# Layer 0 of the later chunks some banks sooner, dense rows padded to 128, no idle matmuls in the tail, last copy in halves

**Profile.** The page is one execution under the profiler, slowest core; times in us unless marked ns, Lnnn a source line. Parts: engine busy times, 40 slices in busy tenths (PEclk is TensorE's granted clock), DMA queues, the critical chain, the costliest instruction groups (busy, mean ns, idle before and its releaser), DMA issues.

```text
span 202.1 us, 3116 instructions; the slowest of 8 cores (199.7 to 202.1 us)
## 1 busy us (share of the span) xinstructions
PE 191.4 (95%) x913; PEld 150.6 (75%) x913; DVE 143.7 (71%) x438; ACT 111.2 (55%) x359; POOL 138.3 (68%) x145
## 2 busy tenths in 40 slices
PE   4883999999999999999999999999999999999995
PEld 3872999665677777767777776777777787887994
DVE  1608975847788789878676867999999889784001
ACT  3520564552667767678576667627465585783011
POOL 1757762134777898989999999987867888982000
PEclk9999699999999999999999999999999999999999
DMA  5899600522335555330002211000000000000000
GB/s 132 215 230 287 196 2 2 188 84 74 100 101 168 191 178 162 106 96 0 2 15 73 71 51 35 11 3 0 0 0 0 3 5 0 0 0 0 3 0 0
DMA packets 6691, 14.07 MB, mean 70 GB/s; under 512 B 1918, under 2 KB 3122, under 8 KB 6674
## 3 DMA queue, kind: packets, MB, share of 16 engines
q1 hardware_dynamic: 6050, 13.49, 22.2%
q0 software_dynamic: 480, 0.12, 0.6%
q10 hardware_dynamic: 144, 0.26, 0.5%
HBM read 9.25 MB, written 0.00 MB: 46 GB/s over the span
## 4 chain that ended last, share of the span: by engine, by line
PE 85%; DVE 7%; another core or an unknown queue 3%; DMA 2%; ACT 1%; issue 1%; DVEq 0%
PE y_ps L919 18%; PE y_ps L911 17%; PE y_ps L916 17%; PE x_ps L885 11%; PE g_ps L797 5%; PE y_ps L1025 4%; PE g_ps L928 4%; DMA ids_sb<-in_ids 2%; DVE emb L654 2%; DVE scaled L643 1%; DVE acc L769 1%; PE g_ps L866 1%; DVE x_lo L722 1%; PE y_ps L858 1%
## 5 line engine op out<-in xcount | busy, mean ns | idle before, releaser
L569 ACT ACTIVATE scaled<-y_ps,x_t 128x128 f32<-128x128 f32 x292 | 83.5, 369 | 51.6 <-PE y_ps L919 47.8
L769 DVE SCALAR_TENSOR_TENSOR acc<-y_ps,x_t,acc 128x128 f32<-128x128 f32 x300 | 84.3, 343 | 15.8 <-PE y_ps L919 15.0
L467 POOL TENSOR_TENSOR scaled<-scaled 128x512 f32<-128x512 f32 x57 | 76.3, 1339 | 24.3 <-ACT scaled L569 19.8
L911 PE MATMUL y_ps<-w_hi,x_hi 128*128 128x512 f32 (+1 forms) x160 | 72.9, 455 | 0.4 <-ACT x_hi L559 0.4
L919 PE MATMUL y_ps<-w_hi,x_lo 128*128 128x512 f32 (+1 forms) x160 | 62.6, 392 | 0.4 <-DVE x_lo L722 0.4
L916 PE MATMUL y_ps<-w_lo,x_hi 128*128 128x512 f32 (+1 forms) x160 | 62.4, 390 | 0.0
L911 PEld LDWEIGHTS y_ps<-w_hi,x_hi 128*128 128x128 f32 x160 | 30.1, 188 | 12.4 <-issue 3.7
L916 PEld LDWEIGHTS y_ps<-w_lo,x_hi 128*128 128x128 f32 x160 | 30.2, 188 | 10.6 <-issue 4.1
L919 PEld LDWEIGHTS y_ps<-w_hi,x_lo 128*128 128x128 f32 x160 | 30.1, 188 | 8.2 <-DVE x_lo L722 1.7
L885 PE MATMUL x_ps<-products,w_sb 117*128 117x512 f32 (+2 forms) x70 | 29.3, 510 | 0.0
L428 POOL DMA_INDIRECT emb<-in_tbl,ids_sb x15 | 15.0, 997 | 9.7 <-DMA ids_sb<-in_ids 3.7
(11 more groups left out here) (109 smaller groups left out, 163.7 us busy)
## 6 DMA issues: line engine op xcount, KB each, us to landing
products<-l_left SPq DMA_DIRECT2D x42, 78.0 KB
w_sb<-in_w SPq DMA_DIRECT2D x3, 832.0 KB, 5.1
g_sb<-in_w SPq DMA_DIRECT2D x2, 768.0 KB
products<-l_left SPq DMA_DIRECT2D x21, 58.5 KB
wt_sb<-in_wt SPq DMA_DIRECT2D x1, 768.0 KB, 4.5
w_sb<-in_tables SPq DMA_DIRECT2D x1, 640.0 KB
w_sb<-in_tables SPq DMA_DIRECT2D x1, 512.0 KB
g_sb<-in_w SPq DMA_DIRECT2D x1, 512.0 KB
```

The lines of the kernel that those rows point to most:

```text
L467: nc.gpsimd.tensor_tensor(total, total, scaled[:, k, n, :], ALU.add).then_inc(pool_step, 1)
L569: end = nc.scalar.activation(scaled[:, g % 2, i, m * H:(m + 1) * H], y_ps[:, (NBANK * g + n) % YRING, m * H:(m + 1) * H], ACT.Copy, scale= ...
L769: nc.vector.scalar_tensor_tensor(into, y, x, into, ALU.mult, ALU.add).then_inc(stepped, 1)
L911: mm(out, hi, w1_hi[:, cols], start=True, stop=False)
```

**Old kernel.**

| What | Value |
|---|---|
| Time, median of 3 runs | 203.19 us (203.06 to 203.66) |
| The profiled execution: time, span | 203.9 us, 202.1 us (slowest of 8 cores, 199.7 to 202.1) |
| TensorE (PE) busy in the span | 191.4 us, 95% |
| VectorE (DVE), ScalarE (ACT), GpSimd (POOL) busy | 71%, 55%, 68% |
| Share of TensorE in the chain that ended last | 85% |
| TensorE's waits for `x1_lo` (L722 to L919) | 0.4 us in 2 waits, longest 0.2 |
| Granted TensorE clock, 60 to 203 us, on this core | 1.00 |
| Granted TensorE clock, 18 to 22 and 22 to 26 us | 0.83 and 0.74; TensorE busy 2.23 of the first 4 us |

**Reference program.**

```python
def _cin_layer(X0, Xi, W, b):                 # X0 [B, 39, 16]
    Wr = W.reshape(H, F0_, Fi)                # H = 128
    return jnp.einsum('hjk,bjd,bkd->bhd', Wr, X0, Xi) + b[None, :, None]

e = jnp.stack([tbl_f[ids[:, f]] for f in range(39)], axis=1)   # B = 1024, D = 16
Xi = X0 = e
for W, b in ((W0, b0), (W1, b1), (W2, b2)):   # three layers
    Xi = _cin_layer(X0, Xi, W, b)
    res.append(Xi.sum(axis=2))                # each [B, 128]
z = jnp.concatenate(res, axis=1)
h = jnp.concatenate([z, dense_ctx], axis=1)   # dense_ctx [B, 16]
h = jnp.maximum(h @ W_top1 + b_top1, 0.0)     # 400 -> 512
h = jnp.maximum(h @ W_top2 + b_top2, 0.0)     # 512 -> 256
y = h @ W_top3                                # 256 -> 1
```

**Modification.** Four things. The plan of chunks 2 to 4 (`LATER`) puts some multiplications and layer-0 matmuls one or two banks sooner, so that the last layer-0 matmul of a chunk moves from bank 6 to bank 4 of the chunk before's last group, and with it the making of `x1_hi`, `x1_lo` and the sum of `x1`. The 16 rows of the dense features and of their weights are stored and loaded as 128 rows, 112 of them zero. The two `warm` matmuls ahead of the last contraction are gone. The copy of the last contraction out of PSUM is made in two halves, and the z3 matmuls from the middle on wait for the second.

```diff
--- before.py
+++ after.py
@@ -140,9 +140,9 @@
               {(0, 1): (0,), (0, 2): (1,), (0, 3): (2,), (0, 4): (3,), (0, 5): (4,), (0, 7): (5,), (0, 8): (6,)},
               (0, 8), (0, 8), (0, 9))
 LATER = Plan({(1, 5): (LEFT,)},
-             {(0, 0): (0,), (0, 5): (1,), (1, 0): (2,), (1, 5): (3,), (2, 0): (4,), (2, 5): (5,), (3, 0): (6,)},
-             {(0, 6): (0,), (1, 0): (1,), (1, 6): (2,), (2, 0): (3,), (2, 6): (4,), (3, 0): (5,), (3, 6): (6,)},
-             (3, 6), (3, 7), (3, 9))
+             {(0, 0): (0,), (0, 5): (1,), (0, 9): (2,), (1, 4): (3,), (1, 9): (4,), (2, 4): (5,), (2, 8): (6,)},
+             {(0, 6): (0,), (1, 0): (1,), (1, 6): (2,), (2, 0): (3,), (2, 5): (4,), (2, 9): (5,), (3, 4): (6,)},
+             (3, 4), (3, 5), (3, 7))
 
 
 def due(entries, r, banks, n):
@@ -177,7 +177,7 @@
 M1, M2 = 512, 256
 C1, C2 = M1 // 128, M2 // 128
 
-WARM = (4, 2)
+WARM = 4
 
 
 W1_PIECES = ((0, 3), (3, 5), (5, 8), (8, 10))
@@ -237,8 +237,9 @@
         w1_lo = sb("w1_lo", [H, F * H], fp32r)
         w2_sb = sb("w2_sb", [H, F, H])
         wt1_sb = sb("wt1_sb", [128, 3, M1])
-        wt1d_sb = sb("wt1d_sb", [D, M1])
-        dense_sb = sb("dense_sb", [D, BT])
+
+        wt1d_sb = sb("wt1d_sb", [128, M1])
+        dense_sb = sb("dense_sb", [128, BT])
         wt2_sb = sb("wt2_sb", [128, C1, M2])
         wt3_sb = sb("wt3_sb", [128, C2])
         bias = sb("bias", [128, 5 + C1 + C2])
@@ -611,7 +612,11 @@
                 end = nc.scalar.activation(diag[:, (NT - 1) % 2, 0:F, b], x0_t[:, NT - 1, :], ACT.Copy, scale=mask[:, b:b + 1])
             end.then_inc(last_diag_made, 1)
             keep_g(NT - 2)
-            keep_g(NT - 1)
+
+            act.wait_ge(g_made, NT)
+            g_last = g_ps[:, 0:FS * SB].rearrange("k (j b) -> k j b", b=SB)
+            for j0, j1 in ((0, FS // 2), (FS // 2, FS)):
+                nc.scalar.activation(g_sb[:, j0:j1, SB * (NT - 1):], g_last[:, j0:j1, :], ACT.Copy).then_inc(g_kept, 1)
             act.wait_ge(z3_made, 1)
             nc.scalar.activation(z3[:, :], z3_ps[:, 0:BT], ACT.Identity, bias=bias[:, 3 + C1 + C2:4 + C1 + C2]).then_inc(z3_kept, 1)
             act.wait_ge(h1_made, 1)
@@ -797,7 +802,7 @@
                     mm(into[:, 0:128], h1[:, 0, :], h1[:, 0, :], start=True, stop=True)
 
             pe.wait_ge(warm_made, 1)
-            warm(WARM[0])
+            warm(WARM)
 
 
             pe.wait_ge(blocks_made, 2)
@@ -1016,12 +1021,13 @@
             wait_read(ends[TURN + 1])
             h1_first(0)
             wait_read(ends[TURN])
-            warm(WARM[1], z3_ps)
             last(*which)
             contract(NT - 1)
             h1_first(1)
             pe.wait_ge(g_kept, NT)
             for j in range(F):
+                if j == FS // 2:
+                    pe.wait_ge(g_kept, NT + 1)
                 end = mm(z3_ps[:, 0:BT], w2_sb[:, j, :], g_sb[:, j, :], start=j == 0, stop=j == F - 1)
             end.then_inc(z3_made, 1)
             for m in range(C1):
@@ -1090,7 +1096,7 @@
                                 np.asarray(inputs["b_top2"]).reshape(C2, 128).T], axis=1),
         "b1": np.asarray(inputs["L0_rec_b1"]).reshape(1, H),
         "wt1": Wt1[:3 * H].reshape(3, H, M1).transpose(1, 0, 2),
-        "wt1d": Wt1[3 * H:],
+        "wt1d": np.concatenate([Wt1[3 * H:], np.zeros((128 - D, M1), Wt1.dtype)], axis=0),
         "wt2": Wt2.reshape(C1, 128, M2).transpose(1, 0, 2),
         "wt3": np.asarray(inputs["W_top3"]).reshape(C2, 128).T,
     }
@@ -1101,7 +1107,7 @@
     per_core = []
     for c in range(CORES):
         mine = slice(c * BT, (c + 1) * BT)
-        own = {"ids": ids[mine], "dense": dense[mine].T}
+        own = {"ids": ids[mine], "dense": np.concatenate([dense[mine].T, np.zeros((128 - D, BT), dense.dtype)], axis=0)}
         per_core.append({f"in_{name}": np.ascontiguousarray(x) for name, x in {**arrays, **own}.items()})
 
     nc = bacc.Bacc("TRN2", target_bir_lowering=False, num_devices=CORES)
```

**Effect.** The edit saved 0.71% of the run time.

The kernel after the change takes 201.88 us, median of 4 runs (201.67 to 202.12), against 203.20 us (203.06 to 203.66) of the kernel before: ratio 0.9929, 95% interval 0.9908 to 0.9950. The profiled execution took 201.98 us with a span of 200.2 us on its slowest core, core 3 (before it was core 7). Which core is slowest changes from run to run: the cores reach their first layer-0 matmul at 30.1 to 32.8 us in this execution and at 31.0 to 33.3 us in that of before. So the traces are compared in stretches between two instructions of one core, which agree on the eight cores of an execution within some 0.06 us. Medians and ratios here leave out the executions in which some cores ran at a lower granted clock and clearly longer.

A forecast was written before the change was run, and what follows sets the result against it. The prediction took TensorE to bound the kernel where the change acts. From 203.19 us it subtracted 0.9 (waits at groups 5 and 9) and 0.64 (idle matmuls), giving 201.65, predicted as 201.7 us, range 201.0 to 202.7 us.

The forecast's parts named there:

- The two gaps: Starts of groups 5 and 9: TensorE's waits for the low part of x1 both close under the new plan, 0.9 us.
- the rival by which TensorE would wait elsewhere: VectorE, its multiplications moved, reads banks late and TensorE waits elsewhere: some 202.6 us; no chance of its own given.
- The idle matmuls: Tail: they stand on the chain ahead of the last contraction; without them it and everything behind start 0.64 us sooner.
- The rows of zeros: Dense features and weights: no TensorE time, since the columns stay; the larger loads go out early and delay nothing visible.
- The halved copy: Tail, ahead of z3: gives nothing, since the chain enters the z3 matmuls from other matmuls, not from the copy.
- The rival, a falling clock: Tail without idle matmuls: some 5 us at the lower clock cost about 2.5 us, ending at 204.1; any slowdown had 0.06.
- The first term: Groups 5 and 9: the new plan closes TensorE's two waits for the low part of x1, 0.9 us.

**Why the prediction was right, and which of its steps were not.**

The measured cause. The change is worth 1.40 us in the stretches that don't depend on when a core gets started, 1.32 us in the medians (203.20 to 201.88). Of it 0.84 us comes from the new plan, which closes two waits of TensorE for the low part of x1. And 0.56 us comes from the tail, where the padding of the dense rows from 16 to 128 alone is enough for the whole gain: with it alone the tail takes 18.38 us in the trace, against 18.96 before and 18.40 with all of the change. (The times of that kernel, 203.50 us against 203.69, scatter too much to show it.) The prediction said 201.7 us from 0.9 for the plan and 0.64 for the idle matmuls.

1. **The two gaps: right.** The prediction read from TensorE's timeline that at groups 5 and 9 one matmul waits for VectorE, 0.45 us each, and that VectorE is idle enough to make its operand sooner. With the new plan alone the stretch from the first layer-0 matmul to the contraction for group 14 fell from 148.2 to 147.4 us on all cores, with no wait for x1's low part left. The term was 0.9 and measured 0.84: 0.45 and 0.42 at the two gaps, less 0.03 at group 13. That 0.03 is also all that there is of the rival by which TensorE would wait elsewhere.

2. **The idle matmuls: the step that failed.** The prediction took their 0.64 us in the chain as what their removal gives, since VectorE's last add ends at 184.32, before they start at 184.56. Two things were wrong in it. First, 0.24 us is no slack: without idle matmuls the last contraction starts 0.26 us behind that add, so it could come only 0.46 us sooner. Where the dense rows stayed 16, taking the idle matmuls out (and halving the copy) moved it from 3.48 to 3.02 us behind the contraction before it, and the tail fell from 18.95 to 18.57 us: 0.38 instead of 0.64. Second, the idle matmuls were not the only work in the way. Ahead of them stand three pairs of top-layer matmuls, which became about 1.05 us shorter with the rows of zeros. TensorE then waits 0.98 us for VectorE, and the idle matmuls fit into that wait. Put back into the kernel after the change they cost nothing: 202.06 us, and a tail of 18.24 us, shorter by 0.16 than without them. What the removal gave was not additional to the padding.

3. **The rows of zeros: wrong about their effect.** The prediction said that they change nothing on TensorE since the columns stay. The columns did stay, but the trace of before showed 0.41 to 0.42 us for a top-layer matmul ahead of the last contraction, of 128 rows too, where matmuls of this size elsewhere in the tail took 0.22 to 0.23 us in the chain. The pairs alternate between 128 and 16 rows. With the first two pairs reordered to 128, 128, 16, 16 the six matmuls took 1.60 us from the first start to the last, 1.98 in the alternating order and 1.11 with 128 rows throughout: 0.16 to 0.17 us for each change of rows on average. With equal rows TensorE loads the weights of a matmul 0.11 us ahead of it, while the one before still runs; across a change the load starts only with its matmul. The Trainium skill, "TensorEngine Tiling (Array Packing)", Key Properties, says that a change of tiling mode, as against a change of tile, drains TensorE. The runs agree with that in that the cost counts changes and not narrow matmuls; whether the 16-row matmuls use such a mode is not shown.

4. **The halved copy: wrong, by 0.13 us.** The prediction held it off the path, because before the change a pair of matmuls ended later than the copy. With 128 rows that pair is shorter, and the copy becomes what z3 waits for: made whole again in the kernel after, it delays z3 by 0.13 us.

5. **The rival, a falling clock: seen, but not in the kernel after.** The prediction priced a tail at the lower clock at 2.5 us. With 16 rows and no idle matmuls it did occur on two of sixteen cores: on one the granted clock was 0.53 and 0.62 for 4 us, and z3 took 10.44 us instead of 8.81, so 1.63 us; on the other, which had lost time earlier too, z3 took 10.33. In the kernel after all eight cores took 8.81 us for z3. That the zeros keep the clock up is not settled by so few.

The first term came out for its reason. That the sum came out near is luck in the tail: the idle matmuls gave 0.38 us with 16 rows and nothing with 128, where 0.64 was forecast, and the rows of zeros and the halved copy, which the prediction put at nothing, brought the tail's gain to 0.56. Whichever work ahead of it was shortened, the last contraction then started on the same VectorE add.

**What to carry to other kernels.**

When two changes shorten the same engine's work ahead of a wait, add nothing up: find what the wait ends on, and take its time with the hand-over as the floor (here 0.10 to 0.26 us behind the add). If matmuls of the same columns show two step lengths, look for what alternates between them; a narrow operand padded with zeros to the rows of its neighbours was worth 0.58 us here for a handful of matmuls. And remeasure what "is off the path" once something beside it gets shorter: the copy of 0.44 us was, until the pair it hid behind shrank.

**What the runs showed of the hardware that was not expected.**

- A change between 128 and 16 rows from one float32 matmul to the next cost 0.16 to 0.17 us on average, in a stream whose steps were otherwise 0.22 us. Without a change the weight load started 0.11 us ahead of its matmul, across a change together with it.
- The hand-over from VectorE's add to TensorE's contraction took 0.26 us when TensorE's last work ahead of its wait was the top-layer matmuls, and 0.10 us when idle matmuls stood behind those, on all eight cores of both. TensorE was idle ahead of the contraction each time (0.98 and 0.38 us); as it was 0.26 us also behind 0.41 us of idle time, with 16 rows in another order, the length of the idle time does not explain it. The cause stays open.
- The granted clock of one core fell to 0.53 behind a stretch of 2 us in which TensorE was busy for 1.60, while another core that ran the same instructions in the same execution kept 1.00. Cores 3 and 5 of the kernel after, with 0.98 us of waiting in the same place, kept 1.00 from 180 to 190 us, and all its cores took 8.81 us for z3.
